# Routed experts: rows gathered by a one-hot-made list instead of scattered into slots

### What does this kernel compute?

```python
# first (L0): capacity = 2 * 1024 // 8 = 256; pos = place of the (choice, token) in its expert's queue
valid = pos < capacity
disp  = zeros((8, capacity, 128)).at[expert, pos].add(where(valid, token_row, 0))
y     = relu(disp @ w1 + b1) @ w2 + b2                    # per expert
out   = sum over both choices of gate * y[expert, pos]
# second (L1): capacity = 320, the heaviest weights of an expert are kept
expert_inputs = zeros((8 * 320 + 1, 128)).at[dispatch].set(h[token])
expert_out    = ((expert_inputs @ pre) * silu(expert_inputs @ gate)) @ post
out           = zeros.at[token].add(expert_out[dispatch] * kept_weight)
```

### What was edited?

The rows go into the DRAM tensor `rows` by two plain stores as soon as they are normalized, one copy for each choice, with rows of zeros behind them. DVE builds two bf16 one-hot matrices from the slot numbers (the lane in a block of 128 slots, and the block, weighted by column and by token), and TensorE multiplies them in 16 accumulating products, which gives the list `row_id`: for each slot the row that fills it, or a row of zeros. POOL gathers the rows of one expert after the other by that list, 16 indirect DMAs in the first block and 20 in the second, and scatters results by the same list, so the marks and their evaluation fall away. TensorE transposes one expert's rows during the expert before it, and the loops over experts are unrolled. The gate columns `gcol` are worked out behind the list.

```diff
     c["first_slot"] = np.broadcast_to(256 * np.arange(8)[None, :], (128, 8))
+    c["first_slot1"] = np.broadcast_to(L1_CAPACITY * np.arange(8)[None, :], (128, 8))
+    c["lane"] = np.broadcast_to(p[None, :], (128, 128))
+    c["block"] = np.broadcast_to(np.arange(20)[None, :], (128, 20))
+    c["column"] = np.broadcast_to(np.arange(2 * T)[None, :], (128, 2 * T))
+    c["one_on"] = p[:, None] + 1
...
-        xn = marked[:, :, 0:D]
+        xn = sb("xn", [128, T, D])
...
-                self.sent = nc.dram_tensor(f"sent{n}", (self.slots + 2 * N, D + 2), F32).ap()
+                self.blocks = self.slots // 128
+                self.rows = nc.dram_tensor(f"rows{n}", (2 * N + self.slots, D), F32).ap()
                 self.made = nc.dram_tensor(f"made{n}", (2 * N + self.slots, D), F32).ap()
+
+            def own_blocks(self, e):
+
+                if not self.pairs:
+                    return [2 * e, 2 * e + 1]
+                return [5 * (e // 2) + i for i in ((3, 4) if e % 2 else (0, 1))]
+
+            def shared_block(self, e):
+                return 5 * (e // 2) + 2
+
+            def new_blocks(self, e):
+
+                return self.own_blocks(e) + ([self.shared_block(e)] if self.pairs and e % 2 == 0 else [])
+
+            def parts(self, e):
+
+                if not self.pairs:
+                    return [(0, 128, 0), (128, 128, 0)]
+                return [(64, 128, 0), (192, 128, 0), (0, 64, 64)] if e % 2 else [(0, 128, 0), (128, 128, 0), (256, 64, 0)]
...
+        block_i = sb("block_i", [128, 2 * T], I32)
         slot_cols = work[:, 1024:1024 + r1.slots]
-
-        def slot_rows(g):
-
-            held = v[:, :, :].rearrange("p b c -> p (b c)") if g < 3 else k
-            at0 = 4 * (D + 2) * (g % 3)
-            return held[:, at0:at0 + 4 * (D + 2)].rearrange("p (n d) -> p n d", d=D + 2)
+        lane_hot = big[:, 0:1024].bitcast(BF16).rearrange("p (c m) -> p c m", m=128)
+        block_hot = big[:, 1024:1344].bitcast(BF16).rearrange("p (c g) -> p c g", c=2 * T)
+
+        def slot_rows(n):
+
+            return v[:, n, :] if n < B else k[:, 128 * (n - B):128 * (n - B) + 128]
...
+                sp.dma_start(r.rows[2 * N:2 * N + r.slots, :].rearrange("(p a) d -> p (a d)", p=128), zeros[:, 0:r.slots]).then_inc(cleared, 16)
...
-            sp.wait_ge(rt_sent, 256 * (n + 1))
-            for g in range(r.groups):
-                sp.dma_start(slot_rows(g), r.sent[512 * g:512 * g + 512, :].rearrange("(n p) d -> p n d", p=128))\
-                    .then_inc(rt_back[g], 16)
+            sp.wait_ge(rows_ready, T * (4 * n + 3))
+            for j in range(2):
+                sp.dma_start(r.rows[N * j:N * j + N, :].rearrange("(t p) d -> p t d", p=128), xn[:, :, :]).then_inc(rt_sent, 16)
...
 
+        def gathered(r, s, experts):
+
+            return 64 * r.n + (48 if r.pairs and s % 2 == 0 else 32) * experts
+
         def pool_routed(pool, r):
-            if r.n == 0:
+            n = r.n
+
+            def gather(e):
+                if e >= 4:
+                    pool.wait_ge(rt_back[e % 4], gathered(r, e % 4, 1))
+                for b in r.new_blocks(e):
+                    pool.indirect_dma_start(slot_rows(b), None, r.rows,
+                                            bass.IndirectOffsetOnAxis(ap=row_id[:, b:b + 1], axis=0)).then_inc(rt_back[e % 4], 16)
+
+            def scatter(e):
+                s = e % 4
+                pool.wait_ge(rt_rows, 8 * n + e + 1)
+                blocks = [(b, result(s)[:, 128 * i:128 * i + 128]) for i, b in enumerate(r.own_blocks(e))]
+                if r.pairs and e % 2:
+                    blocks.append((r.shared_block(e), result(s - 1)[:, 256:384]))
+                for b, data in blocks:
+                    pool.indirect_dma_start(r.made, bass.IndirectOffsetOnAxis(ap=row_id[:, b:b + 1], axis=0),
+                                            data, None).then_inc(rt_made[s], 16)
+
+            if n == 0:
                 pool.wait_ge(cleared, 64)
-            pool.wait_ge(rt_slots, 2 * r.n + 1)
-            for c in range(2 * T):
-                pool.indirect_dma_start(r.sent, bass.IndirectOffsetOnAxis(ap=row_to[:, c:c + 1], axis=0),
-                                        marked[:, c % T, :], None).then_inc(rt_sent, 16)
-            pool.wait_ge(rt_slots, 2 * r.n + 2)
+            pool.wait_ge(rt_sent, 32 * (n + 1))
+            pool.wait_ge(rt_slots, n + 1)
+            for e in range(4):
+                gather(e)
+            for e in range(8):
+                if e < 4:
+                    gather(e + 4)
+                scatter(e)
+
+        def pe_lists(pe, r):
+
+            for h in range(2):
+                pe.wait_ge(rt_hot, 2 * r.n + h + 1)
+                for c in range(T * h, T * h + T):
+                    last = pe.matmul(bank(5)[:, 0:2 * r.blocks], lane_hot[:, c, :], block_hot[:, c, 0:2 * r.blocks],
+                                     start=(c == 0), stop=(c == 2 * T - 1))
+            last.then_inc(rt_list, 1)
...
+            def turn(e):
+                pe.wait_ge(rt_back[e % 4], gathered(r, e % 4, e // 4 + 1))
+                if e >= 2:
+                    pe.wait_ge(rt_cols, 8 * n + e - 1)
+                for i, b in enumerate(sorted(r.new_blocks(e))):
+                    last = pe.transpose(bank(6 + e % 2)[:, 128 * i:128 * i + 128], slot_rows(b), cst("ident"))
+                last.then_inc(rt_turn, 1)
...
+            pe_idle_work(pe, 8)
+            turn(0)
             for e in range(8):
                 s = e % 4
-            peeled(pe, 2, body)
-            y(7, 3)
+                pe.wait_ge(rt_w[s], 32 * n + 16 * (e // 4 + 1))
+                pe.wait_ge(rt_cols, 8 * n + e + 1)
+                cols = slot_cols[:, e * r.capacity:(e + 1) * r.capacity]
+                for c in range(4):
+                    if r.gated:
+                        waitfrom(pe, rt_h, 32 * n, 4 * e + c - 1)
...
+                    if c == 1:
+                        if e:
+                            y(e - 1)
+                        if e < 7:
+                            turn(e + 1)
+            y(7)
...
+            def columns(e):
+                act.wait_ge(rt_turn, 8 * n + e + 1)
+                blocks = sorted(r.new_blocks(e))
+                act.copy(slot_cols[:, 128 * blocks[0]:128 * blocks[-1] + 128],
+                         bank(6 + e % 2)[:, 0:128 * len(blocks)]).then_inc(rt_cols, 1)
+
+            columns(0)
+            for e in range(8):
+                s = e % 4
...
+                    if c == 1 and e < 7:
+                        columns(e + 1)
...
+            shared = place[0] is place[1]
+            for j in range(1 if shared else 2):
+                dve.tensor_tensor(tmp[:, :, 8 * j:8 * j + 8], place[j], rows_of(cst(f"first_slot{r.n or ''}")), ALU.add)
             for j in range(2):
-                dve.tensor_tensor(tmp[:, :, 16 + 8 * j:24 + 8 * j], pick[j], gates[:, :, 0:8], ALU.mult)
                 dve.tensor_reduce(kept[:, T * j:T * j + T], pick[j], AX.X, ALU.add)
-            dve.tensor_scalar(marked[:, :, D + 1], best_atf[:, :, 1], 1.0, None, ALU.add)
             dve.drain()
+                a = 0 if shared else 8 * j
                 dve.tensor_tensor(tmp[:, :, 8 * j:8 * j + 8], tmp[:, :, a:a + 8], pick[j], ALU.mult)
-                dve.tensor_reduce(gcol[:, j, 0:T], tmp[:, :, 16 + 8 * j:24 + 8 * j], AX.X, ALU.add)
-            dve.tensor_scalar(kept[:, :], kept[:, :], -1.0, 1.0, ALU.mult, ALU.add)
+            dve.tensor_scalar(kept[:, :], kept[:, :], -float(r.slots), float(r.slots), ALU.mult, ALU.add)
             dve.drain()
             for j in range(2):
                 dve.tensor_reduce(slot_at[:, T * j:T * j + T], tmp[:, :, 8 * j:8 * j + 8], AX.X, ALU.add)
             dve.drain()
...
-        def dve_rows_made(dve, r):
...
+            dve.tensor_tensor(slot_i[:, :], kept[:, :], slot_at[:, :], ALU.add)
+            dve.drain()
+            dve.tensor_scalar(block_i[:, :], slot_i[:, :], 7, None, ALU.arith_shift_right)
+            dve.tensor_scalar(lane_i[:, :], slot_i[:, :], 127, None, ALU.bitwise_and)
+            for h in range(2):
+                c = slice(T * h, T * h + T)
+                at = hots[:, c, 0:r.blocks]
+                if h == 0:
+                    dve.drain()
+                dve.tensor_tensor(at, block_i[:, c].unsqueeze(2).to_broadcast([128, T, r.blocks]),
+                                  rows_of(cst("block")[:, 0:r.blocks]), ALU.is_equal)
+                dve.tensor_tensor(lane_hot[:, c, :], rows_of(cst("lane")),
+                                  lane_i[:, c].unsqueeze(2).to_broadcast([128, T, 128]), ALU.is_equal)
+                dve.drain()
+                dve.tensor_tensor(block_hot[:, c, 0:r.blocks], at,
+                                  cst("column")[:, c].unsqueeze(2).to_broadcast([128, T, r.blocks]), ALU.mult)
+                dve.tensor_scalar(block_hot[:, c, r.blocks:2 * r.blocks], at, cst("one_on"), None, ALU.mult).then_inc(rt_hot, 1)
```

(201 more changed lines are left out.)

### Where does the old version spend its time?

How to read it: one execution, slowest core, us unless ns; L and a number is a source line. 1 busy time by engine, 2 the same in 40 slices (tenths; PEclk the granted TensorE clock), 3 DMA queues, 4 the chain that set the end, 5 groups by cost and what they waited for, 6 DMA issues and landing times.

```text
span 1036.8 us, 18082 instructions
## 1 busy us (share of the span) xinstructions
PE 812.9 (78%) x6610; PEld 517.7 (50%) x6610; DVE 641.8 (62%) x1780; ACT 324.3 (31%) x741; POOL 256.0 (25%) x345
## 2 busy tenths in 40 slices
PE   6862786559585610999689889999997998997997
PEld 3431572234163400676446556666664665645664
DVE  4672127977678471232689787777776667975444
ACT  3100334945216100322225212222224972521221
POOL 1015234740170005033036100000004643610000
PEclk9995897988988655799889999999998998988999
DMA  9321430000000301230100111111101000000110
GB/s 367 155 82 34 114 99 1 2 2 0 0 3 0 122 0 42 82 117 24 44 1 3 40 31 38 38 38 38 38 15 32 3 3 2 3 1 24 39 31 28
DMA packets 26681, 44.91 MB, mean 43 GB/s; under 512 B 3632, under 2 KB 21424, under 8 KB 25584
## 3 DMA queue, kind: packets, MB, share of 16 engines
q1 hardware_dynamic: 24432, 39.43, 11.4%
q0 software_dynamic: 2176, 4.49, 1.3%
HBM read 34.41 MB, written 9.51 MB: 42 GB/s over the span
## 4 chain that ended last, share of the span: by engine, by line
PE 53%; DVE 18%; POOL 8%; ACT 6%; issue 6%; DVEq 5%; DMA 2%; SPq 0%; ACTq 0%; POOLq 0%
PE ps L309 49%; ACT e L1376 3%; POOL sent L814 3%; DVE big L1609 2%; POOL work L1168 2%; PE ps L293 2%; DVEq L1606 1%; DVE stats L257 1%; POOL big L1155 1%; DVEq L1616 1%; DVE e L2003 1%; PE ps L281 1%; POOL rstd L275 1%; DVE moments L260 1%; DVE work L1447 1%
## 5 line engine op out<-in xcount | busy, mean ns | idle before, releaser
L309 PE MATMUL ps<-xnt,slots 128*128 128x512 f32 x424 | 201.4, 600 | 0.3 <-DVE k L2231 0.2
L309 PEld LDWEIGHTS ps<-slots,big 128*128 128x128 f32 (+1 forms) x1168 | 150.5, 191 | 58.8 <-issue 39.8
L309 PE MATMUL ps<-slots,big 128*128 128x128 f32 (+1 forms) x1168 | 154.6, 279 | 8.4 <-DVE big L2125 5.2
L275 POOL TENSOR_TENSOR rstd<-variance,minus_half 128x4 f32<-128x4 f32 x30 | 30.7, 1023 | 372.5 <-DVE variance L262 372.5
L281 PE MATMUL ps<-cbs 128*128 128x512 bf16 (+1 forms) x245 | 65.3, 391 | 72.0 <-DMA sent<-marked,row_to 44.1
L309 PEld LDWEIGHTS ps<-xnt,slots 128*128 128x128 f32 x424 | 73.8, 193 | 57.2 <-issue 55.3
L1938 ACT ACTIVATE work<-ps 128x512 f32<-128x512 f32 x72 | 42.9, 597 | 146.5 <-PE ps L309 146.5
L1023 DVE SCALAR_TENSOR_TENSOR x<-ps,gcol,x 128x128 f32<-128x128 f32 x288 | 81.1, 344 | 6.6
L2125 DVE TENSOR_TENSOR big<-work,ps 128x512 f32<-128x512 f32 x72 | 49.5, 688 | 45.5 <-ACT work L1938 45.1
L281 PEld LDWEIGHTS ps<-cbs 128*128 128x128 bf16 x245 | 24.9, 110 | 103.0 <-DMA sent<-marked,row_to 26.3
L309 PE MATMUL ps<-big,work 64*128 64x128 f32 (+2 forms) x320 | 58.7, 463 | 17.5 <-POOL work L1671 4.6
(11 more groups left out here) (336 smaller groups left out, 1448.8 us busy)
## 6 DMA issues: line engine op xcount, KB each, us to landing
slots<-in_l2f SPq DMA_DIRECT2D x36, 192.0 KB, 2.4
slots<-in_l1f SPq DMA_DIRECT2D x8, 768.0 KB, 4.2
slots<-in_l0f SPq DMA_DIRECT2D x8, 514.0 KB, 4.1
slots<-in_l3f SPq DMA_DIRECT2D x17, 192.0 KB, 2.4
made<-slots SPq DMA_DIRECT2D x2, 1024.0 KB, 15.6
et<-made SPq DMA_DIRECT2D x16, 128.0 KB, 2.6
v<-sent SPq DMA_DIRECT2D x6, 260.0 KB, 3.5
sent<-slots SPq DMA_DIRECT2D x1, 1300.0 KB, 15.3
```

Of the source, the lines that this page charges most:

```text
L275: pool.tensor_tensor(rstd[:, 4 * h:4 * h + 4], variance[:, 4 * h:4 * h + 4], minus_half[:, 4 * h:4 * h + 4], ALU.pow).then_inc(rstd_ready, 1)
L309: return pe.matmul(o, lhs, rhs, start=start, stop=stop)
```

### What were the times without the change?

| what | before |
|---|---|
| median of 3 runs | 1037.51 us (1036.02 to 1038.04) |
| the profiled execution: its own time, its span | 1038.61 us, 1036.8 us |
| busy: PE, DVE, ACT, POOL | 812.9 (78%), 641.8 (62%), 324.3 (31%), 256.0 us (25%) |
| POOL `sent` scatters (L814) | 32, 31.1 us busy |
| POOL `made` scatters (L821) | 32, 30.7 us busy; 4 more by L825 |
| mean granted clock of TensorE, of full speed | 0.893 |
| granted clock from 86.5 to 105.5 us, and from 392 to 411 us | 0.50, 0.50 |

### What happened to the run time?

The kernel now needs 2.9% less time.

| | before | after |
|---|---|---|
| median | 1037.4 us (4 runs) | 1004.44 us (1001.77 to 1007.08, 4 runs) |
| ratio to before | | 0.9706, 95% interval 0.9676 to 0.9735 |
| profiled execution: its own time, its span | 1038.61, 1036.8 us | 1004.5, 1002.3 us |
| busy: PE, DVE, POOL | 812.9, 641.8, 256.0 us | 809.3, 646.0, 259.9 us |

The account below looks back on a forecast made before the run. It took POOL's scatters and the reload to hold up the first expert in both routed stages, with TensorE setting the pace once experts run. 1037.5 - 15.7 - 10.5 gave about 1011.5 us, range 1003 to 1022.

Parts of the forecast that it names:

- The list is ready about 5 us later than the slot numbers were: Both routed stages, DVE: added one-hot work and short operations make the lists 5 us later than the slot numbers before.
- the two terms of this step (3.5 and 2.3 us): List on DVE and TensorE: one-hot work some 3.5 us net; sixteen bf16 products and five short DVE operations some 2.3.
- A gather costs POOL a scatter's 1.2 us and lands after 2.3 us: Second routed stage, before the first expert: three gathers take 3.8 us on POOL, and landing takes 2.3 us.
- The rival: POOL, both stages: DRAM gathers take about 3.6 us each, so POOL sets the pace; about 1065 us; slower 0.05.
- Second block: first expert 18.7 us earlier, 3 us given back to transposes, gain 15.7: Second routed stage: first expert at 404.5, 18.7 us earlier; later experts' transposes between matmuls cost about 3; gain 15.7.
- it began at the low clock, as forecast: Second routed stage: the first expert still runs at TensorE's low clock; no separate size given.
- First block: TensorE's bias part, not the gathers, ends last; experts from 102.3 us; 2.7 us given back; gain 10.5: First routed stage: gathers landed by 97, bias part ends 97.5; experts 13.2 us earlier, less 2.7 for transposes: 10.5.
- POOL's 39 and 48 us of transfers fit beside the experts: POOL, both stages: 32 and 40 indirect transfers at 1.2 us each take 39 and 48 us, beside the experts.

### Why was the prediction right, and which terms were mis-sized?

The forecast was 1011.5 us (its terms add up to 1011.3), with a range of 1003 to 1022; the kernel took 1004.44 us, 33.0 us less than before where 26 were forecast. In the traces the two routed blocks gave 30.6 us where 26.2 were forecast, and the rest came in blocks that the change doesn't touch. The main cause is the one it named: the first expert no longer waits for all rows to be scattered and reloaded. With all gathers put ahead of all scatters and TensorE made to wait for all of them, the kernel took 1041.91 us, 0.5% more than the kernel before; with that order alone, and no such wait, it kept the gain (1007.55 us beside 1006.61 for the change). So the list, the plain store and the gathers buy nothing by being shorter: a gather holds POOL for 944 ns where a scatter had 962. Only the early start pays: without it nothing is left of the gain.

Step by step:

- **The list is ready about 5 us later than the slot numbers were.** Confirmed, though the two terms of this step (3.5 and 2.3 us) add up to 5.8: in the second block the list came 7.9 us after the slot numbers were begun (377.83 to 385.70), where the slot numbers alone had taken 3.5, so 4.4 us later; in the first block it was 4.7. The two 1024-column comparisons make up 2.4 us of that, 1.22 us each where 1.28 were taken.
- **A gather costs POOL a scatter's 1.2 us and lands after 2.3 us.** Confirmed: one every 1.25 us, landing 2.5 us after its start. But the sum took the 2.3 us from the end of the last gather and so counted its POOL time twice: three gathers and the landing took 5.1 us (386.49 to 391.61) where 3.8 and 2.3 were added. POOL's rate prices a train of transfers, and the landing counts once, from the start of the last one. The rival (a gather holds POOL three times as long, time about 1065 us) falls by the 944 ns. The Trainium skill, in "DMA: Bandwidth & Descriptors", section "Anatomy of one DMA — SWDGE (gpsimd) path", puts a fixed cost of about 2.0 us, mostly completion, on a DMA from this engine, plus bytes over 436 GB/s; an estimate by it is 2.15 us for these 64 KB, and the traces' 2.3 and 2.5 lie a little above it. The Trainium skill, in "Perfetto Trace Analysis", section "DMA Instruction — SWDGE (GPSIMD)", says that the recorded end of such an instruction is the end of descriptor writing, not of the transfer; the trace agrees: the last gather's instruction ends after 0.94 us, and its rows are there 2.51 us after it began.
- **Second block: first expert 18.7 us earlier, 3 us given back to transposes, gain 15.7.** The start came 19.4 us earlier, and that it came so near is partly luck: the POOL time counted twice (1.0 us too much) nearly cancels 0.8 us between the list and the first gather, which the sum left out, and 0.2 us more for the transposes and the copy; the list's 0.6 us are the difference. The larger mis-sized term is what is given back: 0.9 us where 3 were forecast, so that the block gained 18.5 us. The seven later turns are 2.9 us in the chain, as forecast, but they add less, as the next fence shows: from one expert to the next it takes 7.89 us with three transposes (400.41 to 408.30) and 7.78 with two (408.30 to 416.08), where it took 7.61 before, so 0.28 and 0.17 us more. Before, the first of an expert's matmul passes behind the products of the expert ahead took 537 ns and most others 432; behind transposes it takes 435. Only the last expert, ahead of which no rows are left to transpose, has the 537 ns and the 7.61 us again. So a part of the transposes' time stands where TensorE lost it before anyway. And the first expert took 7.2 us with its transposes where it had taken 7.6 without: it began at the low clock, as forecast, but the clock rose 4.8 us after its start and not 6.0. Unrolling the loops of the kernel before left the 7.61 us as they were, so the loops don't do it.

```profile
400.41 5.19 PE ps L308 x32
405.60 0.48 PE ps L882 x3
...
408.30 5.19 PE ps L308 x32
413.49 0.37 PE ps L882 x2
...
416.08 5.22 PE ps L308 x32
```

The same stretch of the kernel before:

```profile
430.75 7.54 PE ps L309 x40
...
438.36 7.54 PE ps L309 x40
```

- **First block: TensorE's bias part, not the gathers, ends last; experts from 102.3 us; 2.7 us given back; gain 10.5.** The rows were there at 96.3, and the experts started at 102.20, by the named chain. That it agrees so closely is again luck in part: the slot numbers came 0.9 us later into the block in this execution, the rest of the chain to the end of the bias part was 0.5 us shorter than forecast, and the idle products with the first turn took 4.1 us and not 4.8. Counted from the start of the block, the start was 13.4 us earlier, where 13.2 were forecast. The mis-sized term is the transposes: 0.22 us each time, 1.5 us in all and not 2.7. The block gained 12.1 us (10.1 in another execution of the same kernel, see the last section).
- **POOL's 39 and 48 us of transfers fit beside the experts.** Confirmed: with all gathers moved ahead of all scatters the kernel took 1007.55 us beside 1006.61 for the change, and in the second block TensorE was busy for 46.7 of the 47.1 us from the start of the second expert to that of the last.
- **Left out of the sum: the clock of a block that isn't touched.** A self-attention block after the second routed block took 56.1 us in place of 58.4. It ran at a granted clock of 1.00 (full speed) throughout, where before a stretch of it had 0.77. That held in all four traces with the early start (56.1 us each time, twice the change and twice with all gathers ahead of the scatters), and not in the three traces of kernels in which TensorE waits for all rows: 58.4 before, 58.2 with the wait put back, and 58.0 with the loops of the kernel before unrolled. So it goes with the early start in these seven traces; which part of the history of the clock makes it wasn't tried. The blocks behind the second routed block also move without an early start: together they took 532.5 us before, 527.0 after, and 525.5 in the kernel before with unrolled loops. So the 30.6 us of the two routed blocks are shown to come from the early start; for the rest it is open.

The stretch of the dip, before:

```profile
535.00:550.00 15.00, 12.54 (x154) 7.48 (x152) 12.64 (x18) 5.38 (x9) 8.13 (x14) 0.77 0.00 1
```

The same part of the block after:

```profile
507.04:521.54 14.50, 11.53 (x192) 7.44 (x194) 13.74 (x21) 6.46 (x11) 9.66 (x17) 1.00 0.01 1
```

And in the kernel that waits for all gathers:

```profile
539.47:553.97 14.50, 11.62 (x148) 7.09 (x148) 12.14 (x17) 5.23 (x9) 8.12 (x14) 0.76 0.00 1
```

The three gains, 12.1 and 18.5 us in the routed blocks and 2.3 in this one, are 32.9. The two spans differ by 34.5; the remaining 1.6 us is the sum of small differences both ways in other blocks (between the routed blocks the changed kernel lost 1.4, in the block just ahead of this one 0.5, and late in the program it won up to 1.7 in one), of a size that the first routed block itself shows between two executions of the same changed kernel (80.0 and 82.0 us).

### What carries over to other kernels?

When a stage has to move all of its data before any of it can be used, look for an order in which the first consumer needs a small part. A gather by destination can be issued part by part, while after a scatter by source an expert's rows are all there only when the whole scatter is. Such a change needs the inverse list; here one-hot matrices and 16 small bf16 products made it for 4.4 and 4.7 us, which paid because 2 or 3 transfers then stood ahead of the first expert rather than 16. Price what was hidden behind the old wait as well: in the first block the bias part, unseen before, became the end of the chain and kept the start at 102.2 us although the rows were there at 96.3.

### What did the runs show of the hardware that wasn't expected?

Executions of one kernel differ by about 1%, in step with the granted clock: six of the changed kernel ran from 1002.7 us at a mean of 0.912 to 1014.36 us at 0.899. In the first routed block, with TensorE doing the same work, one trace has the full clock from 102 us on and another a mean of 0.72 from 102 to 110 us; the block took 80.0 and 82.0 us. The second trace:

```profile
97.00:102.00 5.00, 3.90 (x10) 1.80 (x12) 0.09 (x1) 0.37 (x1) 3.78 (x5) 0.50 0.22 54
102.00:110.00 8.00, 8.00 (x37) 6.88 (x37) 0.42 (x1) 3.92 (x9) 1.86 (x3) 0.72 0.13 29
```

and the first, in which more matmul passes (51 for 37) fit into the same 8 us:

```profile
97.00:102.00 5.00, 3.55 (x10) 1.32 (x10) 1.04 (x1) 0.31 (x1) 3.78 (x5) 0.60 0.20 52
102.00:110.00 8.00, 7.80 (x51) 7.08 (x52) 0.42 (x1) 5.08 (x13) 4.03 (x5) 1.00 0.31 96
```

So a difference of a few us between two kernels is read from the block in which they differ, or from runs beside one another, and not from two totals. The kernel with all gathers ahead of all scatters first took 0.9755 of the time before, where the change had taken 0.9706 on another occasion; run side by side they took 0.9719 and 0.9712.

Idle products ahead of a wait can come too early. In the second routed block of the changed kernel they end at 387.87, and TensorE then stands idle for 3.8 us until the third gather has landed:

```profile
384.29 3.58 PE L280 MATMUL ps<-cbs 128*128 128x512 bf16 x8
391.66 0.90 PE L882 MATMUL ps<-cfs,v 128*128 128x128 f32 x3 [3.79 <-DMA v<-rows,row_id]
393.22 4.61 PE L308 MATMUL ps<-work,slots 128*128 128x320 f32 x8 [0.66 <-ACT work L928]
```

The granted clock was 0.50 while they ran (384.5 to 387.5), 1.00 while TensorE stood idle behind them (388 to 391), and 0.50 again under the first transposes and the first eight passes of the first expert (391.5 to 397.5). Those eight passes took 4.61 us, and the next eight of the same shape, at 1.00, took 2.15. What idle products placed nearer to the landing would give back wasn't tried.
